# Eight layers of attention and feed-forward on one core: the order of the work at the first stage, at one table of masks, and in the last attention

## The chip, the cores and the metric

The kernel runs on one core of one Trainium2 chip. The metric is the device time of one execution in microseconds (us), the median of several runs; less is better.

## What is computed

A residual stream `x` of 32 x 64 tokens and 128 features passes four layers; each adds an attention-like block and then a feed-forward block, both on `layernorm(x)`. The context `ctx` is the same in all layers. The reference, cut to its last lines and to the cell of the first block:

```python
x = x + L0_xattn(ln(x), ctx, ctx, ...)     # mLSTM cell, below
x = x + L0_ffn(ln(x), ...)                 # mixture of 8 experts, 2 chosen, gelu
x = x + L1_xattn(ln(x), ctx, lens, ...)    # 16 heads, mask from the lengths
x = x + L1_ffn(ln(x), ...)                 # mixture of 8, 2 chosen, silu, one shared
x = x + L2_xattn(ln(x), ctx, ..., mask)    # self attention, cross attention, ffn
x = x + L2_ffn(ln(x), ...)                 # ternary weights
x = x + L3_xattn(ln(x), ctx, ctx, ...)     # 16 heads of 8 features
x = x + L3_ffn(ln(x), ...)                 # quantised weights and activations

# the mLSTM cell, per sample and head
cs = cumsum(log_sigmoid(fg)); g = ig - shift(cs)
m  = cs + running_max(g)                   # max of each row of log_D
D  = exp(cs[:, None] + g[None, :] - m)     # lower triangle
C  = (q @ k.T / sqrt(32)) * D
h  = (C / max(abs(rowsum(C)), exp(-m))) @ v;  h = ln(h) * (1 + out_w)
```

## The kernel before, in words

The 2048 tokens are 16 tiles of 128, worked in `PAIRS` = 8 pairs. All activations and weights stay in on-chip memory. Each engine runs its own program, stage after stage, written out by hand; semaphores join them, so what stands first in an engine's program goes first. `banks` are the eight PSUM banks. `ident` is the identity matrix that turns tiles, `qmask` and `tsel` are small selectors that DVE makes (`selectors`, then `selectors_made`).

**The opening** (`first_vector`, `first_scalar`, `first_tensor`, lines 456 to 611). DVE takes the statistics of all tiles, POOL raises the variances to the power -1/2 (`first_root`, L2816), and `apply(p)` normalises pair p into `xn` or `xr` (L477). PE turns the pair (L604), ACT copies it to `xT_all` (L578), and PE adds the pair's part of the gates (L592). The gates of the first four pairs (half 0) lie in one bank, those of the last four (half 1) in another. For each half ACT takes the rows out (`gates_taken_by`, L561 and L562), DVE forms magnitudes (L515), ACT takes an exponential and a logarithm (`logarithms_by`), and DVE makes in `scans(f)` the running sums (L523 to L526), then `g` (L528), which POOL waits for, the running maximum (L530), the operand of the exponents (L532, `rhs_made`) and `m` (L537).

**The mLSTM stage** (`lstm_*`, lines 613 to 910). For each pair PE makes the values (L622), the exponents of D (`exponents`, L654), the products of queries and keys (`products`, L638) and the heads (L668). ACT makes D (`decay`, L706), masked copies of the queries (`queries`, L714; for pairs 0 and 1 POOL makes them, L861) and the sums of the heads (L740, L741). DVE multiplies D and products (`decayed`, L762), forms the normaliser (`sums`, L771 to L779) and, once POOL has taken a power (L903), scales the heads (`scale`, L787). POOL applies `out_w` (L907), DVE adds the residual (`residual`, L794) and normalises the pair for the next stage (`ending`, L341), and PE turns it (`turn_normed`, L374). POOL also builds the left operands of the exponents (`spread`, L869; `selectors`, L876 and L879) and a few tables (`constants`). On DVE `converts()` makes tables that later stages read (L805 to L813), `masks()` scales `neg_len` (L753), and one operation in pair 6 makes `neg_mask` (L831). Only L805, `ow_made`, is read in this stage.

**The first mixture** (`moe`, lines 926 to 1119). PE: router (L957), the expert products up (L965) and down (L975); ACT: gelu (L1013); DVE: `sort` (L1030 to L1041), `add_up` of the pair before, `weigh`, and `combine`, which empties each down bank (L1093). PE waits for a bank that DVE has not emptied. Pair 0 and the last pair are written out; pairs 1 to 6 are a loop.

**The last attention** (`att3_*`). Per pair the scores come in two halves of 1024 columns, u = 0 and u = 1. DVE subtracts the maxima (`soft_in`, L1391 and L1395), ACT takes the exponential (`soft_exp`, L1403), PE turns the result (L2337), ACT stores it (`store_probs`, L1429, two banks for each u), PE multiplies by the values (L2357). `part(s.one)` is pair 0, the body pairs 1 to 6, `part(s.epi)` pair 7. Behind it `hid3_*` finds the largest magnitude of `x`, quantises four blocks of 512 tokens (L2553 to L2646, `q_ready`), and PE multiplies each by four weight blocks (L2570), which ACT passes through gelu (L2581).

`keep_busy(pe, k, n)` issues n products of `ident` with 512 columns of `ctxT_all` into bank k; nobody reads them.

## Time and profile before

| what | us |
|---|---|
| median of 3 runs | 1129.52 |
| lowest, highest | 1127.64, 1130.52 |
| the profiled execution | 1129.02 |
| its span, first to last instruction | 1127.3 |
| busy in the span: PE / DVE / ACT / POOL | 996.3 / 789.1 / 554.7 / 235.5 |

The span is the profiler's; the execution's own time is 1.7 us longer. An engine's busy time says little of what bounds a stage: which wait ended last there does. PE is busy 88% of the span, but its products are pipelined and its clock is granted at one of two levels, 1.2 or 2.4 GHz, which the profile gives as 0.50 and 1.00.

### The profile page before, as it was taken

What the parts mean: (1) busy time and instruction counts of PE and PEld (TensorE: products, weight loads), DVE (VectorE), ACT (ScalarE), POOL (GpSimd) and SP (SyncE); (2) the same over time, 40 slices, a digit from 0 to 9 for tenths busy, and PEclk for the clock granted to TensorE, in tenths of its full rate; (3) what the DMA queues carried; (4) which work ended last, traced back from release to release, by engine and by line L of the source; (5) the groups of instructions that cost most, each with busy time, mean ns of one, the idle gap of its engine ahead of it and who ended that gap; (6) DMA issues with size and microseconds to landing.
All of it is one profiled execution on the core that took longest, in us unless ns stands there. A gap on an engine that the chain in (4) does not pass through costs nothing.

```text
span 1127.3 us, 33269 instructions
## 1 busy us (share of the span) xinstructions
PE 996.3 (88%) x12391; PEld 799.7 (71%) x12391; DVE 789.1 (70%) x1896; ACT 554.7 (49%) x1066; POOL 235.5 (21%) x247
## 2 busy tenths in 40 slices
PE   3869999988999997899979999988999988888877
PEld 3658888866777775788858877767778776556536
DVE  6676667487777776556397577657777678887777
ACT  1344334644565553343355655545566553445533
POOL 4563212122222220332010000000000002235300
PEclk9689999998999998999999999999999999999979
DMA  9300000000000000000000000000000000000001
GB/s 360 147 2 1 0 0 0 1 1 2 1 0 0 0 0 1 1 1 1 1 2 1 0 0 0 1 2 2 0 0 0 1 2 1 1 1 0 1 1 38
DMA packets 5925, 16.21 MB, mean 14 GB/s; under 512 B 729, under 2 KB 4962, under 8 KB 5218
## 3 DMA queue, kind: packets, MB, share of 16 engines
q1 hardware_dynamic: 5858, 15.29, 3.5%
q8 instruction: 46, 0.75, 0.3%
q14 instruction: 21, 0.17, 0.0%
HBM read 14.24 MB, written 1.05 MB: 14 GB/s over the span
## 4 chain that ended last, share of the span: by engine, by line
PE 57%; DVE 14%; issue 13%; DVEq 8%; ACT 3%; POOL 2%; DMA 0%; POOLq 0%; ACTq 0%
PE banks L1800 9%; PE banks L1873 5%; PE banks L1845 5%; PE banks L1507 4%; PE banks L1833 3%; PE banks L975 3%; PE banks L1202 3%; PE banks L1861 2%; PE banks L1550 2%; PE banks L1422 2%; PE banks L1624 2%; PE banks L1537 1%; PE banks L965 1%; PE banks L2337 1%; PE banks L1590 1%
## 5 line engine op out<-in xcount | busy, mean ns | idle before, releaser
L1808 ACT ACTIVATE work<-banks 128x512 f32<-128x512 f32 x128 | 74.9, 600 | 70.8 <-PE banks L1800 70.8
L363 POOL TENSOR_TENSOR rstd<-var,nhalf 128x2 f32<-128x2 f32 x64 | 45.6, 712 | 296.5 <-DVE var L334 289.3
L1403 ACT ACTIVATE work<-work 128x1024 f32<-128x1024 f32 x64 | 68.0, 1062 | 43.9 <-DVEq L1399 26.5
L1800 PE MATMUL banks<-xT_all,weights 128*128 (+1 forms) x384 | 86.2, 380 | 2.3 <-ACT work L1922 1.6
L1956 DVE TENSOR_TENSOR work<-banks,neg_mask 128x512 f32<-128x512 f32 x64 | 40.8, 685 | 63.2 <-PE banks L1833 61.9
L1800 PEld LDWEIGHTS banks<-xT_all,weights 128*128 128x128 f32 x384 | 71.5, 190 | 13.7 <-ACT work L1922 2.4
L1013 ACT ACTIVATE work<-banks,weights 128x256 f32<-128x256 f32 x128 | 53.6, 472 | 56.2 <-PE banks L965 55.4
L1429 ACT ACTIVATE work<-banks 128x512 f32<-128x512 f32 x128 | 67.5, 605 | 14.8 <-PE banks L1422 7.7
L1873 PEld LDWEIGHTS banks<-weights,work 128*128 128x128 f32 x512 | 58.4, 191 | 14.9 <-ACT work L1922 14.9
L975 PE MATMUL banks<-weights,work 128*128 128x128 f32 x512 | 63.1, 276 | 5.4 <-DVE work L1093 5.0
L975 PEld LDWEIGHTS banks<-weights,work 128*128 128x128 f32 x512 | 60.9, 191 | 9.5 <-ACT work L1013 8.1
L1916 ACT ACTIVATE work<-banks 128x512 f32<-128x512 f32 x64 | 34.7, 595 | 59.8 <-PE banks L1861 59.7
L1873 PE MATMUL banks<-weights,work 128*128 128x128 f32 x512 | 60.8, 276 | 3.7 <-ACT work L1922 3.7
L387 ACT ACTIVATE xT_all<-banks 128x256 f32 (+1 forms) x64 | 25.2, 394 | 78.2 <-PE banks L374 78.2
L965 PE MATMUL banks<-xs,weights 128*128 128x256 f32 x256 | 62.2, 390 | 0.0
L1413 DVE TENSOR_TENSOR work<-work,small 128x1024 f32<-128x1024 f32 x48 | 59.0, 1230 | 3.6
L1409 DVE TENSOR_REDUCE small<-work 128x16 f32<-128x1024 f32 x48 | 58.2, 1212 | 0.0
L1422 PE MATMUL banks<-ident,work 128*128 128x128 f32 x384 | 48.8, 281 | 8.9 <-DVE work L1413 8.2
L1727 DVE TENSOR_TENSOR work<-banks,work 128x512 f32<-128x512 f32 x64 | 39.7, 683 | 21.3 <-PE banks L1537 21.3
L1422 PEld LDWEIGHTS banks<-ident,work 128*128 128x128 f32 x384 | 44.1, 144 | 14.6 <-DVE work L1413 9.6
L965 PEld LDWEIGHTS banks<-xs,weights 128*128 128x128 f32 x256 | 47.9, 195 | 5.7
L1766 POOL TENSOR_TENSOR weights<-work 128x512 f32<-128x512 f32 x28 | 42.6, 1524 | 43.5 <-ACT work L1665 43.5
(348 smaller groups left out, 2288.2 us busy)
## 6 DMA issues: line engine op xcount, KB each, us to landing
weights<-wpack SPq DMA_DIRECT2D x1, 5381.5 KB, 32.1
weights<-wpack SPq DMA_DIRECT2D x1, 2060.0 KB, 12.8
weights<-wpack SPq DMA_DIRECT2D x1, 2049.0 KB, 17.2
weights<-wpack SPq DMA_DIRECT2D x1, 1160.5 KB, 19.5
x_all<-x_in SPq DMA_DIRECT2D x2, 512.0 KB, 4.9
ctxT_all<-ctxT_in SPq DMA_DIRECT2D x1, 1024.0 KB, 6.3
out<-x_all SPq DMA_DIRECT2D x8, 128.0 KB, 1.8
rows<-rows_in SPq DMA_DIRECT2D x1, 832.0 KB
```

The source lines that it names most:

```text
L965: ins = pe.matmul(bk[:, c * PT:(c + 1) * PT], upw[:, 2 * j + c, :], xs[:], start=True, stop=True)
L975: ins = pe.matmul(bk[:, (2 * u + e) * D:(2 * u + e + 1) * D], hT[:, k, u * P:(u + 1) * P], dnw[:, k, :], start=(c == 0), stop=(c == 1))
L1013: ins = act.activation(hT[:, 2 * j + c, :], bank(ring.bank(name))[:, c * PT:(c + 1) * PT], ACT.Gelu, bias=w("m0_upb")[:, 2 * j + c:2 * j + ...
L1403: act.activation(sm[:, u, :], sm[:, u, :], ACT.Exp, scale=scale).then_inc(h["exp"].sem, 1)
L1409: v.reduce_sum(rs[:, u, :], every, AX)
L1413: v.tensor_tensor(every, every, rs[:, u, :, None].to_broadcast([P, 16, S]), ALU.mult) \
L1422: ins = pe.transpose(bank(s.bank(name))[:, c * P:(c + 1) * P], sm[:, u, 512 * half + c * P:512 * half + (c + 1) * P], ident[:])
L1429: act.activation(pT[:, u, 4 * half:4 * half + 4, :].rearrange("p c t -> p (c t)"), bank(s.bank(f"p{u}{half}")), ACT.Copy).then_inc(act_emp ...
L1800: ins = pe.matmul(bank(ring.bank(f"qk{c}"))[:, j * PT:(j + 1) * PT], wt[:, 2 * (c % 4) + j, :], cols(src, p), start=True, stop=True)
L1808: act.activation(dst.rearrange("p c t -> p (c t)"), bank(ring.bank(f"qk{c}")), ACT.Copy) \
L1845: pe.matmul(bank(ring.bank(f"v{c}")), vsrc[:, u * P:(u + 1) * P], wv[:, 4 * n:4 * n + 4, :].rearrange("p c f -> p (c f)"), start=True, sto ...
L1873: ins = pe.matmul(ybank[:, u, :], oT[:, u, c, :], wo[:, c, :], start=(c == 0), stop=(c == 7))
```

## The change

It has five parts. (1) In the opening, `scans` is split in `forget_sums` and `running_maxima`. `apply(7)` goes between the two for half 0, and the chain of half 1 moves into `lstm_vector`, with `decayed(0)` between its two parts. (2) `queries(1)` goes from POOL to ACT, ahead of `decay(0)`; POOL makes the operands of pairs 2 and 3 earlier and `constants` in pair 2. (3) The tables go out of the mLSTM stage: `converts` behind the second down bank of the mixture's pair 0, `masks`, with `neg_mask`, behind its last. (4) Unread products: four ahead of pair 5's turn at the end of the mLSTM stage, two at the end of the last attention, three instead of two behind the search for the maximum. A power of 128 x 2 elements that nobody reads opens POOL's program. (5) In the last attention ACT takes the exponential of u = 1 between the two stores of u = 0.

```diff
+        def magnitudes(v, f):
...
+        def forget_sums(v, f):
...
+            v.wait_ge(ln_made, f + 1)
+            v.scalar_tensor_tensor(out=lf, in0=lstm_z[:, here], scalar=0.0, in1=lstm_e[:, here], op0=ALU.min,
+                                   op1=ALU.subtract)
+            v.drain()
+            v.tensor_tensor_scan(lstm_cs[:, here], restart[0:64, here], lf, 0.0, ALU.mult, ALU.add)
+            v.tensor_tensor(ig, ig, lf, ALU.add)
+            v.drain()
+
+        def running_maxima(v, f):
...
+            v.tensor_tensor(lstm_g[:, here], lstm_ig[:, here], lstm_cs[:, here], ALU.subtract).then_inc(g_made, 1)
+            v.drain()
+            v.tensor_tensor_scan(lstm_G[:, here], restart_neg[0:64, here], lstm_g[:, here], -NEG, ALU.add, ALU.max)
+            v.drain()
...
@@ first_vector
-            magnitudes(0)
+            magnitudes(v, 0)
             apply(6)
-            scans(0)
+            forget_sums(v, 0)
             apply(7)
-            magnitudes(1)
-            scans(1)
+            running_maxima(v, 0)
@@ keep_busy moved up unchanged; lstm_tensor
                 heads(p)
+                if p == PAIRS - 1:
+                    pe.wait_ge(*s.emptied(0, f"n{p - 2}"))
+                    keep_busy(pe, s.bank(f"n{p - 2}"), 4)
                 if p >= 2:
                     turn_normed(pe, g_of(s, p) - 1)
@@ lstm_scalar
             logarithms_by(act, 1)
+            act.wait_ge(selectors_made, 1)
+            queries(1)
             decay(0)
@@ lstm_vector (def masks and def converts taken out)
-            decayed(0)
-            converts()
+            magnitudes(v, 1)
+            forget_sums(v, 1)
+            decayed(0)
+            running_maxima(v, 1)
+            v.wait_ge(rest_in, 96)
+            v.tensor_scalar(lstm_ow.rearrange("p (u d) -> p u d", u=2), row("out_w"), 1.0, None, ALU.add) \
+                .then_inc(ow_made, 1)
             decayed(1)
...
                 if p >= 1:
                     residual(p - 1)
-                else:
-                    masks()
                 scale(p)
                 if p + 2 < PAIRS:
                     decayed(p + 2)
-                elif p + 2 == PAIRS:
-                    v.tensor_scalar(neg_mask[:], mask_u8, -NEG, None, ALU.mult)
@@ lstm_pool
             spread(0)
-            queries(1)
             spread(1)
-            constants()
             selectors(0, 4, 8)
+            spread(2)
+            spread(3)
             selectors(1, 0, 8)
-            for p in range(2, PAIRS):
+            for p in range(4, PAIRS):
                 spread(p)
...
+                if p == 2:
+                    constants()
@@ moe, vector: converts without its first operation; masks with both mask operations
                         ins.then_inc(dve_emptied, 1)
+                        if ring is s.body and isinstance(p, int) and j == 1:
+                            converts()
...
                 combine(s.body, 0, 0)
+                masks()
                 prog[att1][5](v)
@@ att3_tensor (last part of the stage), hid3_tensor
                     result(p)
+                    keep_busy(pe, 5, 2)
...
-            keep_busy(pe, 5, 2)
+            keep_busy(pe, 5, 3)
@@ att3_scalar; store_probs takes the halves that it stores
-                store_probs(act, ring, i, 0)
+                store_probs(act, ring, i, 0, halves=(0,))
                 soft_exp(act, p, 1, 8.0 ** -0.5, h3)
+                store_probs(act, ring, i, 0, halves=(1,))
@@ gpsimd, opening
-            g.memset(ident[:], 0.0)
             g.memset(nhalf[:], -0.5)
             g.memset(euler[:], 2.718281828459045)
+            g.drain()
+            g.tensor_tensor(iota8[:, 0:2], euler[:, 0:2], nhalf[:, 0:2], ALU.pow)
+            g.memset(ident[:], 0.0)
             g.memset(headmask[:], 1.0)
```

How it moves instructions, at three places. On DVE, from the end of the opening into the mLSTM stage; before (L477 is `apply`, L515 magnitudes, L528 makes `g`, L762 is `decayed`):

```order
L530 SCALAR_TENSOR_TENSOR work<-restart_neg,work 64x128
L532 TENSOR_TENSOR work<-work,neg_hsel 32x512
L537 TENSOR_TENSOR work<-work 32x128
L477 TENSOR_SCALAR xr<-x_all,small 128x128 x2
L515 SCALAR_TENSOR_TENSOR work<-work 64x128
...
L528 TENSOR_TENSOR work<-work 64x128
L530 SCALAR_TENSOR_TENSOR work<-restart_neg,work 64x128
L532 TENSOR_TENSOR work<-work,neg_hsel 32x512
L537 TENSOR_TENSOR work<-work 32x128
L762 SCALAR_TENSOR_TENSOR work<-banks,work 128x2x128 x2
L805 TENSOR_SCALAR work<-rows 128x256
```

and now (L511 is `apply`, L460 magnitudes, L468 to L472 `forget_sums`, L478 to L487 `running_maxima`, L772 `decayed`, L817 what was L805):

```order
L511 TENSOR_SCALAR xr<-x_all,small 128x128 x2
L478 TENSOR_TENSOR work<-work 64x128
L480 SCALAR_TENSOR_TENSOR work<-restart_neg,work 64x128
L482 TENSOR_TENSOR work<-work,neg_hsel 32x512
L487 TENSOR_TENSOR work<-work 32x128
...
L472 TENSOR_TENSOR work<-work 64x128
L772 SCALAR_TENSOR_TENSOR work<-banks,work 128x2x128 x2
L478 TENSOR_TENSOR work<-work 64x128
L480 SCALAR_TENSOR_TENSOR work<-restart_neg,work 64x128
L482 TENSOR_TENSOR work<-work,neg_hsel 32x512
L487 TENSOR_TENSOR work<-work 32x128
L817 TENSOR_SCALAR work<-rows 128x256
```

`apply(7)` no longer stands behind the running maximum of half 0, nor `decayed(0)` behind that of half 1.

On ACT at the start of the mLSTM stage, before (L571 ends `logarithms_by(1)`, L706 is `decay(0)`, L719 is `maxima(0)`):

```order
L701 ACTIVATE work<-banks 128x8x32
L569 ACTIVATE work<-work 64x128
L571 ACTIVATE work<-work 64x128
L706 ACTIVATE work<-banks 128x512
L719 ACTIVATE small<-banks 128x32
```

and now (L727 is `queries(1)`, L719 `decay(0)`, L732 `maxima(0)`):

```order
L714 ACTIVATE work<-banks 128x8x32
L574 ACTIVATE work<-work 64x128
L576 ACTIVATE work<-work 64x128
L727 ACTIVATE work<-xT_all,qmask 128x256 x2
L719 ACTIVATE work<-banks 128x512
L732 ACTIVATE small<-banks 128x32
```

Two activations of 128 x 256 have come in between the logarithm and the exponential of pair 0.

On DVE in the mixture's pair 0, from `combine` to the tables of the next stage, before (L1093 empties down banks, L1088 the transposed weights):

```order
L341 SCALAR_TENSOR_TENSOR xn<-x_all,mv,rstd 128x128 x2
L1093 TENSOR_TENSOR work<-banks,small 128x256 x6
L1088 COPY small<-banks 8x256
L1093 TENSOR_TENSOR work<-banks,small 128x256 x2
L1494 MEMSET free 128x256
```

and now (L1109 and L1104 are these two, L1078 to L1084 `converts`, L1090 and L1091 `masks`):

```order
L1109 TENSOR_TENSOR work<-banks,small 128x256 x4
L1078 CAST lensf<-work 128x32
L1079 CAST ternw<-work 128x128
L1081 TENSOR_SCALAR ternw<-ternw 128x128
L1083 TENSOR_REDUCE headmask<-headmask 128x8
L1084 TENSOR_TENSOR neg_len<-iseq,lensf 128x2048
L1109 TENSOR_TENSOR work<-banks,small 128x256 x2
L1104 COPY small<-banks 8x256
L1109 TENSOR_TENSOR work<-banks,small 128x256 x2
L1090 TENSOR_SCALAR neg_len<-neg_len 128x2048
L1091 TENSOR_SCALAR neg_mask<-work 128x2048
L1513 MEMSET free 128x256
```

`converts` stands ahead of the third down bank, `masks` behind the last, ahead of `sort` of pair 1.

## Rows read from the trace of the kernel before

**Rows 1.** The page: granted TensorE clock in 40 slices; chain that ended last.

```profile
PEclk9689999998999998999999999999999999999979
...
PE 57%; DVE 14%; issue 13%; DVEq 8%; ACT 3%; POOL 2%; DMA 0%; POOLq 0%; ACTq 0%
```

**Rows 2.** Timeline, opening: start us, busy us, engine, line, operation [idle before <-releaser].

```profile
10.36 2.06 POOL L2818 TENSOR_TENSOR small<-small,nhalf 128x4 f32<-128x4 f32 x2 [9.04 <-DVE small L467]
...
11.54 0.59 DVE L477 TENSOR_SCALAR xn<-x_all,small 128x128 f32<-128x128 f32 x2
...
12.77 0.29 PEld L604 LDWEIGHTS banks<-ident,xn 128*128 128x128 f32 x2 [12.77 <-POOLq L2833]
```

**Rows 3.** Timeline, opening, DVE: `g` of half 0, and `apply(7)`.

```profile
23.22 0.28 DVE L528 TENSOR_TENSOR work<-work 64x128 f32<-64x128 f32 x1
...
26.49 0.58 DVE L477 TENSOR_SCALAR xr<-x_all,small 128x128 f32<-128x128 f32 x2
```

**Rows 4.** The chain that ended last: start us, us, what; two stretches of gate products.

```profile
19.44 0.91 PE banks L592 x8
...
27.82 3.43 PE banks L592 x16
```

**Rows 5.** Timeline, half 1 and pairs 0 and 1 of the mLSTM stage.

```profile
32.03 0.68 DVE L515 SCALAR_TENSOR_TENSOR work<-work 64x128 f32<-64x128 f32 x1 [4.96 <-ACT work L562]
...
36.40 0.91 ACT L714 ACTIVATE work<-xT_all,qmask 128x256 f32<-128x256 f32 x2 [0.17 <-PEq L643]
...
37.35 0.73 DVE L762 SCALAR_TENSOR_TENSOR work<-banks,work 128x256 f32<-128x256 f32 x2
...
41.00 0.75 DVE L762 SCALAR_TENSOR_TENSOR work<-banks,work 128x256 f32<-128x256 f32 x2
...
41.91 0.17 DVE L771 TENSOR_TENSOR small<-small 128x8 f32<-128x8 f32 x1 [0.16 <-issue]
```

**Rows 6.** Timeline, the first power, and `sums` of pairs 3, 6 and 7.

```profile
43.29 2.50 POOL L903 TENSOR_TENSOR small<-small,nhalf 128x8 f32<-128x8 f32 x1 [5.23 <-DVE small L779]
...
58.75 0.17 DVE L771 TENSOR_TENSOR small<-small 128x8 f32<-128x8 f32 x1 [0.16 <-issue]
...
74.82 0.17 DVE L771 TENSOR_TENSOR small<-small 128x8 f32<-128x8 f32 x1 [0.36 <-ACT small L740]
...
78.49 1.23 DVE L831 TENSOR_SCALAR neg_mask<-work 128x2048 f32<-128x2048 uint8 x1
...
81.00 0.17 DVE L771 TENSOR_TENSOR small<-small 128x8 f32<-128x8 f32 x1 [0.16 <-issue]
```

**Rows 7.** Timeline, PE: heads of pairs 1 and 2.

```profile
44.29 1.92 PE L668 MATMUL banks<-work 64*64 64x33 f32 x32 [0.32 <-issue]
...
50.98 1.28 PE L668 MATMUL banks<-work 64*64 64x33 f32 x20 [0.41 <-DVE work L787]
```

**Rows 8.** Timeline, first mixture, pairs 0 and 1.

```profile
97.69 0.76 DVE L1093 TENSOR_TENSOR work<-banks,small 128x256 f32<-128x256 f32 x2 [3.40 <-PE banks L975]
...
102.02 0.17 DVE L1030 COPY small<-banks 128x16 f32<-128x16 f32 x1 [0.18 <-PE banks L965]
...
113.22 2.05 PE L975 MATMUL banks<-weights,work 128*128 128x128 f32 x16 [1.59 <-DVE work L1093]
```

**Rows 9.** Timeline, last attention: pair 4 of the loop, and the last pair.

```profile
1035.67 1.29 DVE L1395 TENSOR_TENSOR work<-banks,small 128x512 f32<-128x512 f32 x2
...
1037.38 1.08 ACT L1403 ACTIVATE work<-work 128x1024 f32<-128x1024 f32 x1
...
1069.56 1.06 ACT L1403 ACTIVATE work<-work 128x1024 f32<-128x1024 f32 x1 [1.10 <-DVEq L1399]
...
1070.65 1.11 PE L2357 MATMUL banks<-work 128*64 128x18 f32 x32
```

**Rows 10.** Busy time in 1084 to 1086 us: PE, PEld, DVE, ACT, POOL, granted clock.

```profile
1084.00:1086.00 2.00, 2.00 (x4) 1.03 (x4) 1.45 (x8) 0.00 (x0) 0.00 (x0) 0.50 0.00 0
```

**Rows 11.** Timeline, ACT: the first gelu of the last stage.

```profile
1089.73 0.69 ACT L2581 ACTIVATE work<-banks,weights 128x512 f32<-128x512 f32 x1 [6.27 <-PE banks L2570]
```

More of the change, by code:

```diff
@@ L611, in first_tensor, with keep_busy @@
             gates(PAIRS - 1)
+        def keep_busy(pe, k, n):
+            for _ in range(n):
+                pe.matmul(bank(k), ident[:], ctxT_all[:, 0:2 * PT], start=True, stop=True)
         def lstm_tensor(pe):
@@ L749, in lstm_vector @@
             s = lstm
-            def masks():
-                v.tensor_scalar(neg_len[:], neg_len[:], -NEG, None, ALU.mult)
-                v.drain().then_inc(converted, 1)
             def decayed(p):
@@ L1076, in vector, with converts, masks @@
             def vector(v):
+                def converts():
+                    v.tensor_copy(lensf[:], lens_i)
+                    v.tensor_copy(ternw[:], tern_i)
+                    v.drain()
+                    v.tensor_scalar(ternw[:], ternw[:], -1.0, None, ALU.add)
+                    v.wait_ge(consts_made, 1)
+                    v.reduce_sum(headmask8[:], headmask[:].rearrange("p (g j) -> p j g", j=8), AX)
+                    v.tensor_tensor(neg_len[:].rearrange("p (b k) -> p b k", k=S),
+                                    iseq[:, None, :].to_broadcast([P, B, S]),
+                                    lensf[:, :, None].to_broadcast([P, B, S]), ALU.is_ge)
+                def masks():
+                    v.tensor_scalar(neg_len[:], neg_len[:], -NEG, None, ALU.mult)
+                    v.tensor_scalar(neg_mask[:], mask_u8, -NEG, None, ALU.mult)
+                    v.drain().then_inc(converted, 1)
                 def combine(ring, i, p):
@@ L1424, in probs_turned, with store_probs @@
                 ins.then_inc(banks_filled, 1)
-        def store_probs(act, s, i, u, pT=pT):
-            for half in range(2):
+        def store_probs(act, s, i, u, pT=pT, halves=(0, 1)):
+            for half in halves:
                 act.wait_ge(banks_filled, s.filled(i, f"p{u}{half}"))
@@ L2073, in bias_row @@
             pe.matmul(y, ones[:], rows[0:1, ROWS.index(name), :], start=True, stop=False)
-        def keep_busy(pe, k, n):
-            for _ in range(n):
-                pe.matmul(bank(k), ident[:], ctxT_all[:, 0:2 * PT], start=True, stop=True)
         def ffn_up(pe, p):
```

53 lines of the change are left out of this document (14 added, 39 removed).

## The prediction

> **What bounds the kernel now.** I read the page first: the chain that ended last is PE for 57%, DVE for 14%, and the granted clock falls below 1.00 mainly in the second slice of 28 us and in the last but one [rows 1]. So the middle of the program is at PE's full pace and is not touched; the change acts on the first 110 us and the last 130. Then I read the timelines there, each for one question: which wait ends last.
>
> In the opening POOL sits idle for 9.04 us and begins its first power at 10.36. It then takes two in a row, 2.06 us, though DVE hands over one block of variances at a time, so the first had lain there. The identity comes after them, and PE begins at 12.77, 0.64 us after DVE's `xn` was ready (11.54 + 0.59) [rows 2]. The turn of pair 7 waits for DVE, which first makes `g`, the running maximum and two more operations of half 0: 23.22 to 26.49 [rows 3]. PE idles meanwhile, and its next 16 gate passes take 3.43 us where 8 took 0.91 before: half the pace [rows 4]. In the mLSTM stage DVE is the one who is late: the chain of half 1, `decayed(0)`, tables, `decayed(1)`, and `sums(0)` at 41.91 [rows 5]. From there a pair costs (58.75 - 41.91)/3 = 5.61 us, later (74.82 - 58.75)/3 = 5.36, and from pair 6 to pair 7 6.18 [rows 5, 6]. In the mixture DVE sets the pace: `sort` of pair 1 begins 0.18 us after its tables, and PE later waits 1.59 us for DVE [rows 8]. In the last attention the exponential of u = 1 begins at 1037.38, though its input was ready at 1035.67 + 1.29 = 1036.96 [rows 9]. At the end the clock is 0.50 [rows 10] and the first gelu comes at 1089.73 [rows 11].
>
> **The change, part by part.** The profiled execution took 1129.02 us (span 1127.3), 0.5 below the median of the runs; all sums are against it.
>
> *Opening.* The unread power pays POOL's late start while DVE still waits for data. PE can begin when `xn` is there: -0.6 us, at least 0 (the late start may have another cause), at most 0.64 [rows 2]. I take -0.6. `apply(7)` then begins at 23.22 - 0.6 = 22.6 and ends at 23.2, 3.9 us earlier than in rows 3. PE idles for about half a microsecond instead of four, so I expect 16 gate passes in 2 x 0.91 = 1.8 us instead of 3.43 [rows 4]. With a turn and a store (27.82 - 27.07, 0.75) and two copies of ACT (32.03 - 31.25, 0.8) half 1 could start at 26.5 [rows 3 to 5]. DVE gets there at the same time: `running_maxima(0)` takes the same 26.49 - 23.22 = 3.27 us as before, now from 23.2. So L515 starts at 26.5 instead of 32.03 [rows 5]: **-5.5 us**, the 0.6 included.
>
> *Half 1 and pairs 0, 1.* From L515 to the second `decayed` took 41.00 - 32.03 = 8.97 us; the parts that stay are unchanged in sum, only turned round. `converts` goes: from the end of the first `decayed` (37.35 + 0.73) to 41.00 are 2.92 us, of which about 0.3 for L805 stays: **-2.6**. Against it, `queries(1)` on ACT, 0.91 us [rows 5], stands ahead of `decay(0)`, for which `decayed(0)` now waits directly. Its cost is between 0 (covered by the running sums of DVE) and 1.1 (with the drain behind it); DVE's sums are about as long as the exponential that follows, which leaves most of it bare: **+0.75**. On POOL that operation goes, so `spread` of pairs 1 to 3 is no later; the four left wait for `g` of half 1 as before and end before the first power is asked for. `sums(0)` starts at 41.91 - 7.35 = 34.55. PE must have the heads of pair 0 by then: its products and exponents have been ready since about 31 if the clock is 1.00, so it has a margin of about 1.5 us.
>
> *Pairs 0 to 7.* The first power lasted 2.50 us [rows 6], beside `masks`; without that operation it is shorter. If PE stays at full pace, three periods of 5.61 become at most 5.36: -0.8 at least, and -1.8 at most, if every period is 5.2. I take **-1.2**. `constants` goes into POOL's gap behind pair 2's weights. They are tables of 16 and 64 columns, and in a period of 5.36 us POOL has one power and two short operations, so I put them at 0, and at +0.5 if they are late. `neg_mask` in pair 6 goes: 6.18 becomes 5.36 less the 0.75 of a `decayed` that pair 6 has not, 4.6: **-1.6** [rows 5, 6]. Of that, 1.23 us are the operation [rows 6], the rest what it held up on POOL and DVE. The four unread products stand ahead of the turn of pair 5. Each is two passes of 512 columns, 8 times one pass of 128 columns (0.91/8 = 0.114 us): 0.9 us, 3.6 together, and they end when pair 5 is ready: 0. What they give is a start of the mixture at full pace. But after two up products PE waits for pair 6 anyway, which DVE normalises at the end of a period, some 4.9 us behind `sums(7)`: 0 too.
>
> The Trainium skill (SBUF — State Buffer, "SBUF: two separate sides") says that DVE in some operations and GpSimd take one port pair as an exclusive lock for the whole instruction, and that the other one is fully blocked. By it the first power lost up to the 1.2 us of `masks`, the term would be -0.8 - 1.2 = -2.0 instead of -1.2, and the sum 1116.9.
>
> *First mixture.* `converts` takes 2.65 us in front of the third down bank, where DVE sat idle for 3.40 [rows 8]: 0, with 0.7 us of cover; if the cover is gone, up to +2.65. `masks` and `neg_mask` are two operations like the 1.23 us of [rows 6]. They stand between `combine` and `sort` of pair 1, which began 0.18 us behind DVE's tables, and PE waits for DVE further on [rows 8]. So nothing covers them: **+2.5**, at least +0.9 (what pair 1 is longer than a later pair, were that slack), at most +2.6.
>
> *Last attention.* In the six pairs of the loop the exponential starts at 1036.96 plus some 0.1 instead of 1037.38 [rows 9], and PE waits for it: -0.34 each, **-2.05**. The second store comes after it, but before its bank is wanted. In pair 7 the exponential waits for DVE until 1069.56 [rows 9]; PE's first half of the heads, which began at 1070.65 [rows 9], needs the second store. That now stands behind the exponential's 1.06 us for 1024 columns and takes half as long for 512, so it ends at 1071.2: **+0.55**.
>
> *End.* PE is now busy from the last result on, so I expect full clock by the search for the maximum. The three unread products then take 3 x 0.9 = 2.7 us instead of 2 x 1.8 = 3.6 [rows 4, 10], the first real product 0.9 instead of 1.8, and the small products before them some 0.3 less: **-2.1**. At 1.2 GHz it would be +1.8 less what waited for DVE, +0.9.
>
> Sum: -5.5 - 2.6 + 0.75 - 1.2 - 1.6 + 2.5 - 2.05 + 0.55 - 2.1 = -11.25. **1129.0 - 11.3 = 1117.7 us.**
>
> **The rivals.** *The clock falls in the first pairs* (chance 0.15). Before, PE ran at half pace there, though hardly idle, as the heads of pairs 1 and 2 stand 6.69 us apart [rows 1, 7]. For it: between the gates and pair 0 PE has short pauses still. Against: the long pause is gone. Then the -1.2 is lost and the heads of pair 0 come 1.3 us late: 1120.2.
>
> *The unread products at the end don't lift the clock* (0.12). For it: the clock stayed at 0.50 in 1084 to 1086, when PE was busy for all 2.00 us [rows 10]. Against: PE now starts 5 us earlier. End +0.9 instead of -2.1: 1120.7. The Trainium skill (TensorE: Matmul & The Clock Gate, "What's actually happening") says the number of cold products differs between runs of one kernel. By that the 3.0 us between these two cases could come and go from run to run.
>
> *The stores give nothing* (0.08): the loop of the last attention is held by another cycle, DVE's, and only the +0.55 of pair 7 is left: 1119.8.
>
> *Slower* (0.03). PE is at 1.2 GHz from pair 0 on and stays so, as it did for pairs 1 and 2. Then a pair takes 6.69 us [rows 7], and seven from 35.9 end at 82.7, 1.7 us later than 81.00 instead of 10.2 earlier: +11.9. The four unread products take 7.2 us and, with router and up products at half pace, push the turn of pair 6 from 4.9 to some 11.5 us behind `sums(7)`: +6.6. Together 1136. It decides where the pair's period passes about 5.9 us.
>
> **How the numbers follow.** The forecast has 0.62: 1117.7, of its own bounds 1115 to 1120.5. The range goes down to 1113.5 for a start that gains more in the pairs than I took (periods of 5.2, no bare `queries`, `masks` partly covered), and up to 1122 to take in the first three rivals. Some 0.3%, 3.4 us, is about what a measurement of this kernel can tell from no change. Only the slow rival is outside on that side: faster 0.95, same 0.02, slower 0.03.
>
> **What would show it.** The second slices of the clock at 0.9 or more instead of 0.6. POOL's first read power before 10 us and PE's first turn near 12.2. `sums(0)` near 34.6 and `sums(7)` near 70.8. DVE idle ahead of the third down bank about 0.7 us instead of 3.40, `sort` of pair 1 2.5 us later against pair 0 than before. In the loop of the last attention a period of 10.5 us, in pair 7 a wait of PE for ACT's second store. The first gelu of the last stage with granted clock 1.00 ahead of it. The forecast is wrong if PE idles over 2 us in pairs 0 to 6, if `sort` of pair 1 is not late, or if the clock is 0.50 when the first quantised block is ready.

## The result, and the profile after

The change takes 1126.22 us (median of 10 runs, 1123.38 to 1128.49), the kernel before 1129.76 (10 runs beside them): ratio 0.9965, 95% interval [0.9954, 0.9977]. That is 3.5 us faster, where 11.8 were forecast from the first median, 11.3 from the profiled execution; it lies outside the range. The profiled execution of the change took 1127.0 us, its span 1125.3, 2.0 less than the span before, and these 2.0 can be laid out step by step:

| stretch of the span | forecast | measured |
|---|---|---|
| to the magnitudes of half 1 (now L460) | -5.5 | -2.81 |
| from there to the first `sums` | -1.85 | -1.72 |
| `sums` of pair 0 to `sums` of pair 7 | -2.8 | -1.99 |
| to the second store of a turned pair in the mixture | +2.5 | +4.19 |
| to the first store of the last attention | 0 | +1.02 |
| from there to the last store but one | -1.5 | +0.04 |
| from there to the end | -2.1 | -0.73 |
| sum | -11.25 | -2.00 |

Zero is the start of the span. A "store" is ACT's copy of a turned pair into `xT_all`; between two of them a stage can be timed in any of the kernels.

The page of the change: the granted clock in 40 slices, and the chain that ended last.

```profile
PEclk9899999999999998999999999999999999999989
...
PE 57%; DVE 15%; issue 13%; DVEq 9%; ACT 3%; POOL 2%; POOLq 0%; ACTq 0%
```

The second slice is at 0.8 where it had been 0.6 [rows 1], and this part of the forecast came. The rest does not show on this page.

The timeline of the opening (start us, busy us, engine, line, operation [idle before <-releaser]):

```profile
10.52 0.73 POOL L2840 TENSOR_TENSOR iota<-euler,nhalf 128x2 f32<-128x2 f32 x1 [9.54 <-issue]
...
11.22 0.20 POOL L2841 MEMSET ident<- 128x128 f32 x1
...
11.78 1.99 POOL L2834 TENSOR_TENSOR small<-small,nhalf 128x4 f32<-128x4 f32 x2
12.83 0.60 DVE L511 TENSOR_SCALAR xn<-x_all,small 128x128 f32<-128x128 f32 x2 [1.17 <-POOL small L2834]
...
13.73 0.70 POOL L2849 TENSOR_SCALAR_AFFINE_SELECT ident<-ident 128x128 f32<-128x128 f32 x1
...
14.54 0.29 PEld L609 LDWEIGHTS banks<-ident,xn 128*128 128x128 f32 x2 [14.54 <-POOLq L2851]
```

The unread power did not bring POOL's start forward. It began at 10.52, where the first read power had begun at 10.36 [rows 2], and everything that now stands behind it in POOL's program, the memsets and the identity too, came after that. PE begins 1.77 us later than before.

The timeline from half 1 to the first power of the mLSTM stage (L727 is `queries(1)`, L719 the exponential of `decay(0)`, L772 `decayed(0)`):

```profile
29.22 0.48 DVE L460 SCALAR_TENSOR_TENSOR work<-work 64x128 f32<-64x128 f32 x1 [0.27 <-ACT work L567]
...
30.45 0.91 ACT L727 ACTIVATE work<-xT_all,qmask 128x256 f32<-128x256 f32 x2
...
31.38 1.04 POOL L872 COPY work<-ident 64x1024 f32<-64x1024 f32 x1 [0.17 <-issue]
31.42 1.14 DVE L472 TENSOR_TENSOR work<-work 64x128 f32<-64x128 f32 x1
...
31.46 0.60 ACT L719 ACTIVATE work<-banks 128x512 f32<-128x512 f32 x1
...
32.70 0.76 DVE L772 SCALAR_TENSOR_TENSOR work<-banks,work 128x256 f32<-128x256 f32 x2
...
37.38 0.17 DVE L781 TENSOR_TENSOR small<-small 128x8 f32<-128x8 f32 x1 [0.16 <-issue]
...
38.76 1.64 POOL L899 TENSOR_TENSOR small<-small,nhalf 128x8 f32<-128x8 f32 x1 [1.41 <-DVE small L789]
```

Half 1 starts at 29.22 instead of 32.03 [rows 5], the first `sums` at 37.38 instead of 41.91 [rows 5], and the first power takes 1.64 us instead of 2.50 [rows 6]. The same timeline, further on; PE waits 3.98 us, and then its products run at half pace (1.98 us for the 8 products of L664, which took 1.08 in pair 0):

```profile
47.03 0.69 PE L374 MATMUL banks<-ident,xn 128*128 128x128 f32 x2 [3.98 <-DVE xn L341]
...
48.51 1.98 PE L664 MATMUL banks<-work 128*64 128x256 f32 x8
...
74.48 0.17 DVE L781 TENSOR_TENSOR small<-small 128x8 f32<-128x8 f32 x1 [0.16 <-issue]
```

The timeline of the first mixture, pairs 0 and 1:

```profile
94.15 1.23 DVE L1090 TENSOR_SCALAR neg_len<-neg_len 128x2048 f32<-128x2048 f32 x1
95.29 1.22 DVE L1091 TENSOR_SCALAR neg_mask<-work 128x2048 f32<-128x2048 uint8 x1
...
97.90 0.17 DVE L1028 COPY small<-banks 128x16 f32<-128x16 f32 x1 [0.18 <-issue]
...
109.26 3.65 PE L973 MATMUL banks<-weights,work 128*128 128x128 f32 x16 [4.24 <-DVE work L1109]
```

Two things are to be seen in the last row. PE waits 4.24 us for DVE instead of 1.59 [rows 8], which is the delay of the two mask operations; and the 16 products behind the wait take 3.65 us instead of 2.05, since the clock fell in it.

In the middle, whose code the change leaves as it is, one stretch differs. PE's timeline before and now (L1861 and L1880 are one line of the source):

```profile
902.65 2.19 PE L1861 MATMUL banks<-work 64*64 64x64 f32 x121 [1.13 <-issue]
```

```profile
899.79 2.28 PE L1880 MATMUL banks<-work 64*64 64x64 f32 x125 [1.37 <-issue]
...
903.20 0.33 PE L1880 MATMUL banks<-work 64*64 64x64 f32 x3 [1.12 <-issue]
```

Before, PE pauses once, now twice, and the profile names no engine that it waits for in these pauses. From the store ahead of them to the next it takes 21.07 us instead of 19.65.

The timeline of the last attention, PE in pair 1:

```profile
1000.62 0.69 PE L2381 MATMUL banks<-ident,work 128*128 128x128 f32 x2 [2.58 <-DVE work L2510]
1001.10 1.06 PE L2324 MATMUL banks<-xT_all,weights 128*128 128x256 f32 x2
...
1002.81 1.49 PE L2351 MATMUL banks<-ident,work 128*128 128x128 f32 x8
```

In the loop the two products of L2324 take 0.69 us and the eight of L2351 1.04; here they are at half pace, behind a wait of 2.58. The end, first as busy time and granted clock by stretches (columns as in [rows 10]), then PE's timeline:

```profile
1080.00:1082.00 2.00, 0.68 (x3) 0.28 (x3) 1.44 (x5) 0.38 (x1) 0.00 (x0) 1.00 0.00 0
1082.00:1084.00 2.00, 1.88 (x4) 1.25 (x5) 1.49 (x8) 0.00 (x0) 0.00 (x0) 0.56 0.00 0
1084.00:1086.00 2.00, 2.00 (x4) 0.77 (x3) 1.77 (x5) 0.00 (x0) 0.00 (x0) 0.59 0.00 0
```

```profile
1075.71 1.22 PE L2388 MATMUL banks<-weights,work 128*128 128x128 f32 x4 [0.56 <-ACT work L2465]
1076.73 2.92 PE L621 MATMUL banks<-ctxT_all,ident 128*128 128x512 f32 x4
1080.90 0.41 PE L374 MATMUL banks<-ident,xn 128*128 128x128 f32 x2 [1.25 <-DVE xn L341]
...
1082.55 4.36 PE L621 MATMUL banks<-ctxT_all,ident 128*128 128x512 f32 x6
```

The clock did rise behind the first two unread products (1.00 at 1080 to 1082), and fell again while PE stood 1.25 us idle and had only small products. The three unread ones then took 4.36 us where the forecast had 2.7.

### The profile page after: what moved, and what is told of

It reads as the page before. It is cut to its first block, busy times and chain, and to the rows that moved or that the text cites. A ratio compares the mean times of both kernels' runs of the same rounds, so it can differ in the third digit from the quotient of the medians.

```text
span 1125.3 us, 33301 instructions
## 1 busy us (share of the span) xinstructions
PE 994.2 (88%) x12405; PEld 796.2 (71%) x12405; DVE 790.0 (70%) x1896; ACT 556.7 (49%) x1068; POOL 235.5 (21%) x247
## 4 chain that ended last, share of the span: by engine, by line
PE 57%; DVE 15%; issue 13%; DVEq 9%; ACT 3%; POOL 2%; POOLq 0%; ACTq 0%
PE banks L1819 9%; PE banks L1892 5%; PE banks L1864 5%; PE banks L1526 4%; PE banks L973 3%; PE banks L1852 3%; PE banks L1221 3%; PE banks L1569 2%; PE banks L1880 2%; PE banks L1441 2%; PE banks L1643 2%; PE banks L1556 1%; DVE xn L341 1%; PE banks L1609 1%; DVEq L1979 1%
## 6 DMA issues: line engine op xcount, KB each, us to landing
weights<-wpack SPq DMA_DIRECT2D x1, 2060.0 KB, 12.9
weights<-wpack SPq DMA_DIRECT2D x1, 1160.5 KB, 19.7
```

## The experiments

Three questions were put: where the opening lost what was forecast, whether the masks cost a wait or a wait and a clock, and what the stores and the end are worth when single executions differ.

**Opening: the unread power.** Two kernels, both made from the change. The first takes the power out:

```diff
+            g.memset(ident[:], 0.0)
             g.memset(nhalf[:], -0.5)
             g.memset(euler[:], 2.718281828459045)
-            g.drain()
-            g.tensor_tensor(iota8[:, 0:2], euler[:, 0:2], nhalf[:, 0:2], ALU.pow)
-            g.memset(ident[:], 0.0)
```

> The change without the unread power that opens POOL's program; the memsets stand in their old order. Theory: POOL's first power begins at about 10.4 us whatever stands ahead of it, and the unread one pushed the memsets, the identity and the first read power behind that point. Then PE's first turn goes back from 14.54 to about 12.8, half 1 begins near 27.0 instead of 29.22, and the time falls by 2 us against the change (ratio to the kernel before near 0.995 if the rest is as in the profile). Rival: the 1.8 us of the opening are a difference between executions of the first data transfers or of code loading; then the first turn stays near 14.5 in this kernel too, and the time does not move.

Measured: 1124.72 us, ratio 0.9955 [0.9936, 0.9974]. The first read power at 10.10, PE's first turn at 12.55, half 1 at 26.89, 2.33 us earlier than in the change; 0.42 of them POOL's start, which was 10.10 against 10.52. The median is 1.5 us below that of the change, less than the intervals can tell apart, so the price of the power is read from the traces. The second kernel makes the identity first and keeps the power behind it:

> The change with the identity made first on POOL (its memset and the selection of the diagonal), and the unread power behind it. Theory 'the power alone is late': the selection runs before 3 us and only the powers wait until about 10.4; the unread power still costs its own 0.7 us, so DVE's first xn is at about 12.5 and PE's first turn at about 13.1, 1.4 us earlier than in the change. Rival 'every operation of POOL that is no memset waits for the same late start': the selection itself begins at about 10.4, the powers behind it, and the first turn comes at 14 or later.

Measured: 1125.06 us, ratio 0.9960 [0.9940, 0.9979]. POOL's timeline in that kernel:

```profile
10.59 0.28 POOL L2839 TENSOR_SCALAR_AFFINE_SELECT ident<-ident 128x128 f32<-128x128 f32 x1 [9.58 <-issue]
...
11.35 0.74 POOL L2845 TENSOR_TENSOR iota<-euler,nhalf 128x2 f32<-128x2 f32 x1
```

The rival holds: the selection of the diagonal, which waits for nothing, also began only at 10.59, and the first turn at 14.27. The median (1.2 us below that of the change) decides nothing either way. So it is not the power alone that is late but POOL's first operation that is no memset, a power or a selection. Over all 18 profiled executions it began between 9.82 and 11.28 us, whatever the kernel. From there to PE's first turn it was 4.01 to 4.03 us in the ten kernels that open with the power, 2.41 to 2.79 in the four that don't, and 1.83 to 2.02 in three with the identity between the first and second read power. The unread power costs 1.2 to 1.6 us.

**The masks.** Made from the change: `neg_mask` goes ahead of the last down bank of pair 0, the scaling of `neg_len` behind the first down bank of the last pair:

```diff
-                    v.tensor_scalar(neg_mask[:], mask_u8, -NEG, None, ALU.mult)
...
+                        if ring is s.body and isinstance(p, int) and name == "down3":
+                            v.tensor_scalar(neg_mask[:], mask_u8, -NEG, None, ALU.mult)
...
+                        if ring is s.last and j == 0:
+                            masks()
...
                 combine(s.body, 0, 0)
-                masks()
```

> The change with the two mask operations taken from between combine of pair 0 and sort of pair 1: neg_mask stands ahead of the last down bank of pair 0, where DVE waited 1.15 us, and the scaling of neg_len in the last pair of the mixture, behind its first down bank, where DVE waited 6.21 us. Theory: they cost 2.5 us of waiting and, through the long pause of PE ahead of its down products in pair 1 (4.24 us), another 1.7 us of products at half pace: then sort of pair 1 is 2.3 us earlier against pair 0, the down products of pair 1 take about 2.05 us instead of 3.65, and the time falls by 4 us. Rival 1: the half pace there is a dip of this one execution: then only 2.4 us. Rival 2: DVE's lead there is lost elsewhere in the mixture's loop: under 1 us.

Measured: 1120.76 us, ratio 0.9934 [0.9909, 0.9959]. The row that answers to 109.26 above:

```profile
104.23 2.05 PE L973 MATMUL banks<-weights,work 128*128 128x128 f32 x16 [1.24 <-DVE work L1110]
```

The wait is down from 4.24 to 1.24 us, and the half pace is gone. From the store of the turned pair 7 to the next it takes 17.49 us, 22.12 in the change, 17.84 before: 4.6 us. Rival 1 falls too: all eleven profiled kernels with the masks in their place wait 4.23 to 4.25 us there and run the 16 products in 2.76 to 3.68, all four with the masks apart wait 1.24 or 1.25 and take 2.05.

**The end as before.** No unread products behind the last result, two instead of three later:

> The change with the unread products of the end as before: none behind the last result of the last attention, two instead of three behind the search for the maximum. Theory: the added ones let the clock rise and fall again, so that the three ran at half pace and the end gained about 0.2 us: then the first gelu of the last stage stands as far behind the last result as in the kernel before, and the time is within 0.5 us of the change. Rival: the clock at the end differs from execution to execution and the change gains 2 us in most of them: then this kernel is 2 us slower than the change.

Measured: 1124.91 us, ratio 0.9965 [0.9947, 0.9984]. From the last result (L2388) to the end of the span it took 49.39 us, 49.59 in the change. In the profiles the added products gained nothing here against this kernel, as the theory says. The median is 1.3 us below that of the change, more than the 0.5 expected, but within the intervals. And the next two kernels show that this is half of the truth.

**Products in two more pauses.** Each is the change with products of `keep_busy` added:

```diff
+                if p == 2:
+                    keep_busy(pe, s.bank("qb2"), 4)
```

> The change with four more unread products, in the pause of 3.98 us that PE makes ahead of the first turn of the mLSTM stage, behind the heads of pair 2 and in a bank that is free then. Theory: the clock of 0.57 from 44 to 52 us comes from that pause, and it makes the period from pair 2 to pair 3 6.16 us where its neighbours at full clock take 5.17 to 5.20: then the clock stays at 1.00 there, that period is about 5.2 and all behind it 1 us earlier. Rival: the products end too late and hold up the turn (3.6 us at full pace, 7.3 at half), and the period grows.

Measured: 1120.26 us in one execution. The period was 5.18, as the theory says. But 1 us did not stay: in the next periods (5.65 and 5.70 later on) and in the mixture's first groups the clock fell elsewhere (8 up products 2.72 us instead of 1.89), and the second store of the mixture came 85.29 us after the magnitudes of half 1, in the change 84.20. That is 1.1 us lost. The 6.7 us by which its span is shorter came from places where its code is the change's: 1.4 up to half 1, 4.6 in the middle, 2.0 at the end. The end, on PE:

```profile
1071.01 0.71 PE L2390 MATMUL banks<-weights,work 128*128 128x128 f32 x4 [0.56 <-ACT work L2467]
1071.56 1.88 PE L621 MATMUL banks<-ctxT_all,ident 128*128 128x512 f32 x4
...
1077.20 2.84 PE L621 MATMUL banks<-ctxT_all,ident 128*128 128x512 f32 x6
1079.91 2.84 PE L2588 MATMUL banks<-xT_all,weights 128*128 128x512 f32 x6
```

Here the last result ran at full pace (0.71 us instead of 1.22), the clock stayed, and from it to the end it was 47.49 us. The second kernel has three products behind the result:

```diff
-                    keep_busy(pe, 5, 2)
+                    keep_busy(pe, 5, 3)
```

> The change with three instead of two unread products behind the last result of the last attention. Theory: the clock, which had risen at the end of the two, fell again through PE's pause of 1.25 us and the small products behind it; a third product of 0.9 us at full pace leaves 0.3 of the pause: if that is enough, the clock is 1.00 until the first real product, which begins 10.1 us or less behind the projection of the last result instead of 11.04. Rival: the pauses between the small products around the search for the maximum, 0.14 to 0.40 us each and PE at them only 0.27 to 0.50 us, let it fall all the same: then 11.0 again.

Measured: 1123.02 us in one execution. 8.90 us from the result to the first real product, 47.52 to the end, with a result at full pace here too. The kernel before this one has the same 8.90 with two products, so what the third is worth is not shown.

**The stores.** Together again in all pairs:

```diff
-                store_probs(act, ring, i, 0, halves=(0,))
+                store_probs(act, ring, i, 0)
                 soft_exp(act, p, 1, 8.0 ** -0.5, h3)
-                store_probs(act, ring, i, 0, halves=(1,))
```

> The change with both stores of u = 0 ahead of the exponential of u = 1, as before. Theory: the split gives 0.35 us in each pair of the loop and costs 0.57 in the last pair: then the loop of the last attention has a period of 10.87 us again instead of 10.52, and the last pair is 0.5 us shorter, 1.5 us more in all. Rival: the period of 10.5 comes from something else of the change: then it stays.

Measured: 1122.26 us in one execution, period 10.87 to 10.92 instead of 10.52, the interval up to the last store but one 4.91 instead of 5.50: these terms are right. But from the first to the last store but one it took 89.73 us, as before (89.72) and as in the change (89.76). With the stores together the clock had fallen in pair 0, where it is hidden behind DVE (first to second store 12.22 us, second to third 18.60), with the stores split in pair 1 (10.68 and 21.12). I took the split in pair 0 for the cause:

> The change with the stores of u = 0 split in the five pairs of the loop (pairs 2 to 6) alone, together in pairs 0, 1 and 7. Theory: splitting them in pair 0 brings PE 1.6 us earlier to a point where DVE is the late one; PE then waits 2.58 us for DVE's normalised heads instead of 0.99, its clock falls, and its next products lie on the path at half pace: +2.55 in pair 1 against -1.57 in pair 0. Together in pairs 0 and 1 that goes: the stretch from the first store of the last attention to the last but one takes about 88.0 us instead of 89.76 in the change and 89.72 in the kernel before. Rival: the split in the loop itself brings that fall of the clock, one pair later, or the 0.35 us of each pair come only behind a split pair 1: then 89 or more.

Measured: 1125.99 us in one execution, 10.67 and 21.34 us, 89.07 in all. The theory falls: up to pair 1 this kernel's instructions are those of the kernel with the stores together. Three more runs:

> The kernel before, once more. Theory A: whether the clock falls in pair 0 of the last attention (its scores and turns at half pace, 1.6 us, unseen behind DVE) or in pair 1 (2.5 us, seen) is settled by where the execution stands, not by the kernel: then this execution may take 10.7 us from the first to the second store of the last attention and 21.2 to the third, instead of 12.25 and 18.57. Theory B: it belongs to the order of the stores in all pairs: then 12.25 and 18.57 again.

> The kernel before with the split stores alone. From the first store of the last attention to the last but one it took 89.72 us. Step of the prediction: -0.35 in each of the five pairs of the loop, +0.57 in the last: 88.5 (and 0.999 of the time) if the clock falls in pair 0 as in the kernel before; 89.6 if it falls in pair 1, as in all executions of the change. Theory B says 89.6 in every case.

> The change with both stores of u = 0 ahead of the exponential in all pairs, once more. Theory A: the fall of the clock may come in pair 1 now (21.2 us from the second to the third store) though the kernel is the one that had it in pair 0. Theory B: 12.2 and 18.6 us again.

Measured: 1129.47 us with 12.14 and 18.67; 1126.71 us (12 runs, ratio 0.9987 [0.9967, 1.0008], which cannot be told from 1) with 12.26 and 18.23; 1122.39 us with 12.27 and 18.55. Split alone took 88.30 from first to last but one, where 88.5 was expected. All executions together:

| stores in pairs 0 and 1 | clock falls in pair 0 | falls in pair 1 |
|---|---|---|
| together in all pairs | 89.72, 89.72, 89.73, 89.74 | none seen |
| together there, split in the loop | 88.08, with products added in pair 1 (below) | 88.86, 89.07 |
| split | 88.30, 88.38, 88.54, 88.56 | 89.56, 89.69, 89.73, 89.76, 89.76, 89.77, 89.92 |

The third line has both, and so have the first two together, whose instructions in this stage are the same up to there. So the order of the stores does not settle the place, and theory B falls. Theory A asks for more, that one and the same kernel has both, and this was not seen: the two kernels that were profiled twice had the fall in pair 0 both times. What does settle it stays open.

**Rest of the parts.** The mLSTM stage without its four unread products:

> The change without the four unread products ahead of the turn of pair 5 in the mLSTM stage. Theory: they are worth nothing in time, since PE waits for pair 6 behind the first two up products anyway: then the store of pair 6 and that of pair 7 stand as far behind sums(7) as in the change (5.41 and 16.8 us), though the first up products take 3.8 us for 8 instead of 1.97. Rival: without them the clock is at half in the router and the up products of the first mixture too, and the third and later groups come late: 1.5 us later at the turn of pair 7, as in the run with four more products in pair 2.

Measured: 1122.89 us in one execution. From DVE's sum in `sums(7)` (now L787) to the stores of pairs 6 and 7 4.83 and 16.32 us, in the change 4.83 and 16.24, though the first 8 up products took 3.44 us instead of 1.97. In this execution they gained nothing there. And `queries(1)` on POOL again:

> The change with the queries of pair 1 on POOL again, ahead of the operand of pair 1. Theory: on ACT they stand ahead of the exponential of pair 0 and cost 0.75 us of the way from the magnitudes of half 1 to the first sums (8.16 us); on POOL they delay the operands of pairs 1 to 3: then that way takes 7.4 us if POOL is in time. Rival: DVE's running sums cover them on ACT, so the way stays at 8.1 or more; and POOL, which starts its operands at 26.4, comes later with the operand of pair 1 and holds PE up: longer than 8.16.

Measured: 1128.36 us in one execution, and 9.15 us from the magnitudes of half 1 to the first `sums` instead of 8.16: the rival. Its timeline shows why:

```profile
28.17 0.61 POOL L870 COPY work<-ident 64x512 f32<-64x512 f32 x1 [0.17 <-issue]
28.18 0.74 DVE L460 SCALAR_TENSOR_TENSOR work<-work 64x128 f32<-64x128 f32 x1
...
29.67 0.60 POOL L863 TENSOR_TENSOR work<-work,tsel 32x256 f32<-32x256 f32 x1
29.67 0.75 DVE L468 SCALAR_TENSOR_TENSOR work<-work 64x128 f32<-64x128 f32 x1 [0.75 <-ACT work L576]
```

Against DVE's chain of half 1, POOL's copies stand 1.2 us later (one begins 0.01 us ahead of L460, in the change 1.26), and DVE's operations there take 0.74 and 0.75 us instead of 0.48 and 0.29.

**Put together.** No unread power, the identity between the first two read powers, the masks apart, the end as before:

> The change with what the first four runs speak for: no unread power on POOL, the two mask operations in pauses of DVE, the unread products of the end as before; besides, the identity is completed between POOL's first and second read power, not behind both. Theory: the parts add up: -2.3 for the power, -4.6 for the masks, -0.2 for the end, -0.4 for the identity, 7.5 us against the change and 11 against the kernel before (ratio 0.990). Rival: what is gained ahead is lost to pauses of PE and dips of its clock further on, as a good part of the gain of the change was: then under 5 us against the change, ratio 0.992 or more.

Measured: 1117.30 us, ratio 0.9887 [0.9858, 0.9916]: 12.9 below the kernel before, and clear of the interval of the change. Then with the stores split in the loop alone and three unread products in both places of the end:

> All mended parts together: the kernel with three parts mended (1117.3 us), with the stores split in the loop alone, and with three unread products behind the last result and three behind the search for the maximum. Theory: 1.8 us less for the stores, and for the end between 0.2 and 2.1 us less, according to the clock in which the last result falls: 1114.3 us, ratio to the kernel before 0.986. Rival: the gains are given back in pauses of PE further on: within 1 us of 1117.3, ratio 0.9885.

Measured: 1115.59 us, ratio 0.9876 [0.9848, 0.9904]: the best median, though its interval overlaps the last one's. And two more products in PE's pause in pair 1:

> The mended kernel with two more unread products in PE's pause of 2.6 us in pair 1 of the last attention, ahead of the turn of the heads. Theory: the clock no longer falls there, the four groups behind it run at full pace, and the stretch from the second to the third store takes 19.8 us instead of 21.2: 1.4 us less, median about 1114. Rival: the clock falls a pair later instead, or the products, at half pace, end behind DVE's heads: no gain.

Measured: 1115.88 us, ratio 0.9889 [0.9866, 0.9911], no gain that can be told. Its profile does not decide on the pause: in that execution the clock fell in pair 0 (first to second store 11.64, second to third 19.37 us). Whether work in the pause keeps the clock up stays open.

## Why the prediction was wrong

**The unread power** is the step that failed first. The prediction said "-0.6 us, at least 0, at most 0.64", and took it that an unread power pays POOL's late start. It measured +1.2 to +1.6. The bound "at least 0" was worked out only for a power that is free; what stands behind it on POOL, the identity that PE waits for, was not counted, though the row of the first turn's weight load names POOL as its releaser [rows 2]. Of the -5.5 the rest came: half 1 began at 29.22, 2.7 us behind the forecast 26.5, of which 0.6 are the gain that did not come, 1.8 the turn that came later than before, and 0.3 a longer way from the turn to half 1 (14.68 us instead of 14.33). Without the power that way was 14.34.

**Half 1, and queries on ACT.** The forecast sum of -1.85 measured -1.72, and that is partly luck. The term +0.75 for `queries(1)` took the wait for ACT's exponential as the one that ends last. In the trace L719 ends at 32.06 and DVE's own L472 only at 32.56, 0.14 us ahead of `decayed(0)`: DVE's sums covered `queries(1)`. What took the room of the term is L472 itself, 1.14 us beside POOL's copy where half 0 has 0.26. And on POOL, at this place of the new order, `queries(1)` cost 1.0 us more (9.15 against 8.16).

**Pairs 0 to 7.** -2.8 was forecast, -1.99 measured. Periods at full pace are 5.14 to 5.20 us, as at the lower end of the bounds, and the first is 4.59. The last was to be 4.6 and is 5.14. And the clock fell twice: at PE's wait of 3.98 us, with a period of 6.16, and again, with one of 5.66 (granted clock 0.57 in 58 to 62 us). This is the first rival in part, worth 1.0 and 0.5 us and not 2.5. The row on the first power bears out the Trainium skill (SBUF — State Buffer, "SBUF: two separate sides"), by which one operation holds the shared port pair and the other is fully blocked. The trace agrees, with 1.64 us instead of 2.50 once `masks` is gone, and with L472, which began 0.04 us behind a copy of POOL of 1.04 us and took 1.14.

**Masks in the mixture** measured +4.2 to +4.6 where the prediction had "+2.5, at least +0.9, at most +2.6". The mechanism was right, and so was the wait (from 1.59 to 4.24 us, 2.65 more). The step that failed is the upper bound: it took the wait as all there is, and left out that a pause of PE of this length is followed by products at half pace, 1.6 us more. `converts` was hidden, as forecast.

**The middle** was put at 0, since its code is untouched. It took 1.02 us more here, and 866.4 to 874.4 us in the 18 profiled executions. Some of that goes either way: one stretch took 26.24 us in the kernel before, 28.34 in the change and 25.89 in the kernel with the end as before. But the stretch shown above took 19.4 to 19.7 us, with one pause of PE, in all three executions whose opening and mLSTM stage are the old ones, and 21.1 to 23.3, with two, in 13 of the 15 others. The two exceptions are the kernel with four more unread products in the mLSTM stage (19.8) and the one without them (19.4). So 1.4 us of loss seem to hang on how many instructions PE's program has ahead of it, which the prediction did not count; why is not shown, and no run tested it alone.

**Last attention.** The terms -0.34 and +0.55 measured -0.35 and +0.4 to +0.7 (the interval up to the last store but one, 5.33 to 5.59 us against 4.91). The sum of -1.5 is -1.2 to -1.4 where the clock falls in pair 0 (88.30 to 88.56 against 89.72). In the profiled execution, and in seven of eleven with the stores split, it fell in pair 1, and that costs 1.3 us in the mean. The terms held; what the sum left out is that this stage has two places for the fall of the clock, one hidden and one not.

**End.** "I expect full clock by the search for the maximum": it was full there and fell before the first real product. Result to end of span, by what is issued:

| unread products | us from the last result to the end |
|---|---|
| 0 and 2 | 50.11, 49.74, 49.39, 48.98, 48.97 |
| 2 and 3 | 49.59, 49.58, 49.53, 49.56, 49.59, 49.61, 49.58; 48.07, 47.99, 47.49 |
| 3 and 3 | 48.53, 48.31, 47.52 |

The forecast of -2.1 exists (47.5 to 48.1), in three executions of ten, two of them the kernel with the stores together; in the other seven the gain is 0. The mean gain is 0.4 us. Rival 2 was the more frequent case, with +0.9 too dear. What decides between the two outcomes is not shown. The Trainium skill (TensorE: Matmul & The Clock Gate, "What's actually happening") says that the count of products at the low clock differs between runs of one kernel; the traces agree so far as they go, with 49.6 and 47.5 us behind the same instructions of this stage, though in kernels that differ ahead of it. The prediction cited it for a rival and then gave 0.12 to what happened in seven of ten.

**The chances.** Faster by over 0.3% got 0.95, and the ratio of 0.9965 is only just beyond that. Every term of clock stood at its best value, and the range down to 1113.5 and up to 1122 allowed for one of the rivals at a time, where several misses of the same sign met. One of its own signs of being wrong came as well: PE idled for 3.98 us within pairs 0 to 6, where over 2 was the sign.

## What to carry to other kernels

An operation that is put first to pay a late start pays only if the start belongs to that operation; move nothing behind it that another engine waits for, until a run has shown that the start moves. A delay in front of PE costs its own length up to the point where PE's pause lets the clock fall, and then the half pace behind it as well: here 2.5 us of delay cost 4.2. A gain that hangs on the clock came in some profiled executions and not in others, and one profile cannot tell how often; put a chance on it, not a term. Time each stretch against the same stretch of other kernels before a gain is put down to an edit: untouched code differed here by up to 8 us. Work that has to stand somewhere goes where its engine waits for several microseconds (here 6.21 in the last pair of the mixture), not between two operations that another engine waits for.

## What the runs showed of the hardware

POOL's first operation that was no memset began at 9.82 to 11.28 us in all 18 profiled executions, even with nothing to wait for, while its memsets ran before 1 us. What it waits for was not found. DVE's L472 took 1.14 us instead of 0.26 when it began just behind a copy of POOL, and the copy of POOL beside L1084 (2.28 us) 1.94 instead of 0.40: either engine can be the one that is held up. And the same instructions of the last attention, in kernels that differ ahead of it, ran with a clock that fell in pair 0 or in pair 1, 1.3 us apart in the mean.
